# Graph attention, first layer: seven eighths of a unit's weights turned by VectorE in two-group instructions, one block by TensorE, and the output turned back in the second round

### What does this kernel compute?

```python
h = jnp.maximum(_layernorm(x), 0.0)
q, k, vv = per_head(h) * SCALE, per_head(x2), per_head(v)      # 8 x 4096 x 64
scores = jnp.einsum('hnd,hmd->hnm', q, k)
scores = jnp.where(adj > 0, scores, NEG_FILL)
attn = jax.nn.softmax(scores, axis=-1)
x = x + jnp.einsum('hnm,hmd->hnd', attn, vv)                   # heads side by side
# the second layer: graph attention on the result with W, a and the same adj
```

### What does the change do?

The flipped part grows from 768 to 896 columns, so that one block of 128 is left for TensorE and ScalarE. One flip now takes two groups, and waits for both. The sums of the rows for the denominator go through four small products with 32x32 output blocks in place of one product, a masking multiply and a reduction on VectorE. `turn_out` moves from the fourth round to the second; the 16 steps of `weigh` are now 2 steps in round 0 and 7 each in rounds 2 and 3.

```diff
--- before.py
+++ after.py
@@ -351,19 +351,19 @@
 
 
     G8 = 8
-    FLIP = 768
+    FLIP = 896
     JN = (QTR - FLIP) // P
     NB = FLIP // 32
     STEPS, FLIP_STEPS = BLK, NB // 2
     W = UNITS
     UP = 2 * GROUPS
-    stack2, stack4, pick = stacks
+    stack2, stack4 = stacks
     with ExitStack() as ctx:
         sb = lambda n, shape, dt: ctx.enter_context(nc.sbuf_tensor("b_" + n, shape, dt))
         z = sb("z", [P, 2, G8, QTR], F32)
         adj_sb = sb("adj", [P, 2, 4, QTR], I32)
         k_sb = sb("k", [P, 2, 4, 512], F32)
-        pt = sb("pt", [P, JN, G8 * P], F32)
+        pt = sb("pt", [P, 2, G8 * P], F32)
         q_sb = sb("q", [P, 2, SUB * P], F32)
         o_sb = sb("o_sb", [P, 2, SUB * P], F32)
         res = sb("res", [P, 2, SUB, P], F32)
@@ -371,9 +371,7 @@
         top = sb("top", [32, 4, 2], F32)
         nm = sb("nm", [P, 2, G8], F32)
         rs = sb("rs", [P, 2, G8], F32)
-        den = sb("den", [P, G8], F32)
-        rsum = sb("rsum", [P, SUB], F32)
-        rinv = sb("rinv", [P, SUB], F32)
+        rinv = sb("rinv", [P, 2, SUB], F32)
         s_ps = ctx.enter_context(nc.psum_tensor("b_s_ps", [P, 4, 512], F32))
         t_ps = ctx.enter_context(nc.psum_tensor("b_t_ps", [P, G8 * P], F32))
         o_ps = ctx.enter_context(nc.psum_tensor("b_o_ps", [P, 2, 512], F32))
@@ -631,8 +629,11 @@
                 pe.wait_ge(s["exp"], u.at(G8, G8 * du + G8))
                 if u.exists(du - 2):
                     pe.wait_ge(s["added"], u.at(1, du - 1))
-                pe.matmul(o_ps[:, sl, 384:384 + G8], stack4[:], rs[:, sl, :], start=True, stop=True,
-                          skip_group_check=True).then_inc(s["den"], 1)
+                for i in range(4):
+                    mm = pe.matmul(o_ps[32 * i:32 * i + 32, sl, 384:384 + SUB], stack4[:],
+                                   rs[:, sl].rearrange("p (s k) -> p s k", k=4)[:, :, i], start=True, stop=True,
+                                   tile_position=(0, 32 * i), skip_group_check=True)
+                mm.then_inc(s["den"], 1)
 
             def weigh(u, du, n):
 
@@ -675,19 +676,16 @@
                     scores(u, 2 * r)
                     scores(u, 2 * r + 1)
                     if r == 0:
-                        for n in range(FLIP_STEPS, FLIP_STEPS + 2):
+                        for n in range(FLIP_STEPS, STEPS):
                             weigh(u, -2, n)
                     if r == 1:
-                        for n in range(FLIP_STEPS + 2, STEPS):
-                            weigh(u, -2, n)
                         turn(u, -1, 0)
                         total(u, -1)
+                        turn_out(u, -2)
                     if r == 2:
-                        turn(u, -1, 1)
                         for n in range(FLIP_STEPS // 2):
                             weigh(u, -1, n)
                     if r == 3:
-                        turn_out(u, -2)
                         for n in range(FLIP_STEPS // 2, FLIP_STEPS):
                             weigh(u, -1, n)
 
@@ -737,11 +735,13 @@
                     accum_out=mx[:, sl, g:g + 1]).then_inc(s["masked"], 1)
 
             def flip(u, du, g):
+
                 if not u.exists(du):
                     return
                 sl = (u.j + du) % 2
-                dve.wait_ge(s["exp"], u.at(G8, G8 * du + g + 1))
-                nc.vector.transpose(z[:, sl, g, 0:FLIP], z[:, sl, g, 0:FLIP]).then_inc(s["flipped"], 1)
+                dve.wait_ge(s["exp"], u.at(G8, G8 * du + g + 2))
+                both = z[:, sl, g:g + 2, 0:FLIP]
+                nc.vector.transpose(both, both).then_inc(s["flipped"], 2)
 
             def add_up(u, du):
                 if not u.exists(du):
@@ -749,18 +749,13 @@
                 sl, parity = u.j % 2, ((u.j + du) % 4) // 2
                 dve.wait_ge(s["den"], u.at(1, du + 1))
                 dve.wait_ge(s["o_turned"], u.at(1, du + 1))
-                nc.vector.tensor_tensor(den[:], o_ps[:, sl, 384:384 + G8], pick[:], ALU.mult).then_inc(s["sums"], 1)
-                dve.wait_ge(s["sums"], u.at(3, 3 * du + 1))
-                nc.vector.tensor_reduce(rsum[:], den[:].rearrange("p (s g) -> p s g", s=SUB), AX.X, ALU.add)\
-                    .then_inc(s["sums"], 1)
-                dve.wait_ge(s["sums"], u.at(3, 3 * du + 2))
-                nc.vector.reciprocal(rinv[:], rsum[:]).then_inc(s["sums"], 1)
-                dve.wait_ge(s["sums"], u.at(3, 3 * du + 3))
+                nc.vector.reciprocal(rinv[:, sl], o_ps[:, sl, 384:384 + SUB]).then_inc(s["sums"], 1)
+                dve.wait_ge(s["sums"], u.at(1, du + 1))
                 dve.wait_ge(res_in[parity], u.loop * 4 + 16 * ((u.j + du) // 4 + 1))
                 for sub in range(SUB):
                     r = res[:, parity, sub, DH * sl:DH * sl + DH]
                     ins = nc.vector.scalar_tensor_tensor(
-                        out=r, in0=o_ps[:, sl, 256 + DH * sub:256 + DH * sub + DH], scalar=rinv[:, sub:sub + 1],
+                        out=r, in0=o_ps[:, sl, 256 + DH * sub:256 + DH * sub + DH], scalar=rinv[:, sl, sub:sub + 1],
                         in1=r, op0=ALU.mult, op1=ALU.add)
                 ins.then_inc(s["added"], 1)
 
@@ -768,8 +763,7 @@
                 for r in range(4):
                     masked(u, 2 * r)
                     masked(u, 2 * r + 1)
-                    for g in (2 * r, 2 * r + 1):
-                        flip(u, *((-1, g + 4) if r < 2 else (0, g - 4)))
+                    flip(u, *((-1, 2 * r + 4) if r < 2 else (0, 2 * r - 4)))
                     if r == 0:
                         make_mask(u)
                     if r == 3:
@@ -808,15 +802,10 @@
             def body(u):
                 exp(u, -1, 6)
                 exp(u, -1, 7)
+                copy_o(u)
                 copy_out(u, 0)
-                exp(u, 0, 0)
-                exp(u, 0, 1)
-                copy_o(u)
-                exp(u, 0, 2)
-                copy_out(u, 1)
-                exp(u, 0, 3)
-                exp(u, 0, 4)
-                exp(u, 0, 5)
+                for g in range(6):
+                    exp(u, 0, g)
 
             walk(act, body, 2)
 
...
```

More of the change, by code:

```diff
@@ L1189, in graph_layers @@
         stack2 = ctx.enter_context(nc.sbuf_tensor("stack2", [P, DH], F32))
-        stack4 = ctx.enter_context(nc.sbuf_tensor("stack4", [P, 4, 32], F32))
-        pick = ctx.enter_context(nc.sbuf_tensor("pick", [P, 2, 4], F32))
+        stack4 = ctx.enter_context(nc.sbuf_tensor("stack4", [P, 32], F32))
         f2 = ctx.enter_context(nc.sbuf_tensor("f2", [P, V_ALL], F32))
@@ L1208, in _ @@
                 n = 0
-                for tile in (ident, stack2, stack4, pick):
+                for tile in (ident, stack2, stack4):
                     nc.gpsimd.memset(tile[:], 0.0).then_inc(made, 1)
@@ L1213, in _ @@
                 for tile, shift, pattern, count in ((ident, P, [[-1, P]], 1), (stack2, DH, [[-1, DH]], 2),
-                                                    (stack4, 32, [[0, 4], [-1, 32]], 4)):
+                                                    (stack4, 32, [[-1, 32]], 4)):
                     for i in range(count):
@@ L1218, in _ @@
                         pool.wait_ge(made, n)
[L1219 to L1222, removed]
         idp = (ident, made)
@@ L1247, in graph_layers @@
             attend0(nc, x, x1_dram, v, v_sb, mask, early, early_loads, adj, x2t, q_dram, mask_dram, idp,
-                    (stack2, stack4[:].rearrange("p k r -> p (k r)"), pick[:].rearrange("p s g -> p (s g)")), sem)
+                    (stack2, stack4), sem)
             prepare1(nc, x1_dram, early, early_in, w_sb, w_in, a, v1_dram, v_sb, f1_dram, part_dram, f2, idp, sem,
```

### What does the profiler show before the change?

How to read it: one execution, slowest core, us unless ns; L and a number is a source line. 1 busy time by engine, 2 the same in 40 slices (tenths; PEclk the granted TensorE clock), 3 DMA queues, 4 the chain that set the end, 5 groups by cost and what they waited for, 6 DMA issues and landing times. The chain is left out here.

```text
span 4996.8 us, 142039 instructions
## 1 busy us (share of the span) xinstructions
PE 4795.4 (96%) x46338; PEld 2758.1 (55%) x46338; DVE 4659.4 (93%) x6650; ACT 3709.5 (74%) x5774; POOL 1253.0 (25%) x5139
## 2 busy tenths in 40 slices
PE   3899999999999999999987999999999999999999
PEld 1444444444444444444444666666666666666666
DVE  5999999999999999999878999999999999999997
ACT  2555566666666666666525999999999999999998
POOL 1555555555555555555400000000000000000000
PEclk7999999999999999999998999999999999999999
DMA  9777755233533335232333111231114121142120
GB/s 267 171 167 168 165 129 109 63 81 65 112 68 74 73 71 110 67 81 64 70 140 117 59 75 58 110 99 61 72 57 151 57 76 57 73 135 75 57 74 25
DMA packets 307149, 474.92 MB, mean 95 GB/s; under 512 B 87392, under 2 KB 186208, under 8 KB 288656
## 3 DMA queue, kind: packets, MB, share of 16 engines
q1 hardware_dynamic: 307088, 474.18, 35.7%
HBM read 406.52 MB, written 67.57 MB: 95 GB/s over the span
## 5 line engine op out<-in xcount | busy, mean ns | idle before, releaser
L789 ACT ACTIVATE b_z<-b_z,b_nm 128x1024 f32<-128x1024 f32 x1024 | 1168.8, 1142 | 708.8 <-POOLq L584 708.8
L734 DVE CUSTOM_DVE_ANT_0 b_z<-b_s_ps,mask 128x1024 f32<-128x1024 f32 x1024 | 1206.2, 1213 | 102.5 <-PE b_s_ps L607 96.1
L1147 ACT ACTIVATE d_z<-d_z,d_nm 128x1024 f32<-128x1024 f32 x1024 | 1187.3, 1159 | 21.9 <-DVE d_nm L1095 21.9
L607 PE MATMUL b_s_ps<-b_k,b_q 64*32 64x512 f32 x16384 | 1040.7, 604 | 103.5 <-DVE b_mx L734 66.3
L1167 ACT ACTIVATE d_pt<-d_t_ps 128x1024 f32<-128x1024 f32 x1024 | 1053.4, 1029 | 40.9 <-PE d_t_ps L999 40.9
L999 PE MATMUL d_t_ps<-ident,d_z 128*128 128x128 f32 x8192 | 1015.7, 277 | 0.4 <-ACT d_pt L1167 0.4
L1015 PE MATMUL d_o_ps<-d_pt,v 128*64 128x256 f32 x8192 | 997.5, 385 | 0.3 <-ACT d_pt L1167 0.2
L999 PEld LDWEIGHTS d_t_ps<-ident,d_z 128*128 128x128 f32 x8192 | 885.7, 141 | 167.0 <-ACT d_z L1147 77.9
L744 DVE STREAM_TRANSPOSE b_z<-b_z 128x768 f32<-128x768 f32 x1024 | 938.7, 955 | 1.8 <-ACT b_z L789 1.8
L1067 DVE SCALAR_TENSOR_TENSOR d_z<-d_f_low,f,d_f_bc 128x2048 f32<-128x2048 f32 (+1 forms) x256 | 736.9, 2879 | 1.5 <-DMA d_f_low<-f 1.5
L1085 DVE CUSTOM_DVE_ANT_0 d_z<-d_z,mask 128x2048 f32<-128x2048 f32 (+1 forms) x256 | 721.4, 2818 | 0.2 <-DVE d_z L1067 0.2
(11 more groups left out here) (92 smaller groups left out, 3257.7 us busy)
## 6 DMA issues: line engine op xcount, KB each, us to landing
mask<-masks SPq DMA_DIRECT2D x128, 1024.0 KB, 6.7
mask<-masks SPq DMA_DIRECT2D x384, 256.0 KB, 6.8
b_adj<-in_adj SPq DMA_DIRECT2D x128, 512.0 KB, 9.1
masks<-mask SPq DMA_DIRECT2D x128, 256.0 KB, 4.1
b_q<-queries SPq DMA_DIRECT2D x256, 64.0 KB, 2.6
d_f_bc<-f SPq DMA_DIRECT2D x8, 2048.0 KB, 7.1
d_f_low<-f SPq DMA_DIRECT2D x8, 1536.0 KB, 10.8
b_k<-in_x2t SPq DMA_DIRECT2D x16, 512.0 KB, 7.4
```

The costliest lines, as they stand in the source:

```text
L607: mm = pe.matmul(s_ps[32 * i:32 * i + 32, bank + j, :], q_sb[DH * j:DH * j + DH, h2, 32 * g:32 * g + 32], k_sb[DH * j:DH * j + DH, h2, i, ...
L734: nc.vector.tensor_tensor_reduce(out=z[:, sl, g, :], in0=s_ps[:, bank:bank + 2, :].rearrange("p b n -> p (b n)"), in1=mask[:, slot, g, :], ...
L789: nc.scalar.activation(z[:, sl, g, :], z[:, sl, g, :], ACT.Exp, bias=nm[:, sl, g:g + 1], accum_out=rs[:, sl, g:g + 1]).then_inc(s["exp"], 1)
L1147: nc.scalar.activation(zc, zc, ACT.Exp, bias=nm[:, v8:v8 + 1], accum_out=rs[:, v8, e:e + 1]).then_inc(s["exp"], 1)
```

### How fast was the old version?

| what | before |
|---|---|
| median of 3 runs | 5000.19 us (4998.08 to 5001.81) |
| profiled execution | 4998.68 us, span 4996.8 us |
| PE, DVE, ACT, POOL busy over the span | 96%, 93%, 74%, 25% |
| L744, flip of 128x768 | 1024 of them, 938.7 us busy, mean 955 ns |
| L752, L754, L757 in 800 to 1600 us | mean 127, 161, 166 ns |
| L702, conversion of the mask in 200 to 600 us | 20 of them, 45.0 us busy, mean 2251 ns |

### Faster or slower?

Change in run time: +0.86%.

The changed kernel takes 5044.51 us, median of four runs (5043.73 to 5050.77), against 5001.0 us (4998.08 to 5003.98) for the kernel before in the same comparison. The ratio is 1.0086, with a 95% interval of 1.0072 to 1.0099: slower by 0.9%. The profiled execution took 5050.77 us, the longest of the four, with a span of 5049.0 us, so the two profiles stand 52.2 us apart while the medians stand 43.5 us apart.

The account below looks back on a forecast made before the run. The prediction took a closed ring between VectorE and TensorE to bound the kernel: 8.5 + 0.1 + 3.2 + 1.9 + 3.2 + 1.35 = 18.25 us a unit. 96 x 0.3 + 32 x 0.15 = 34 us more gave 5033 us, range 4985 to 5062.

Parts of the forecast that it names:

- a pair of flips: On VectorE, one flip of two groups: 1.83 us at 768 columns, about 2.02 predicted at 896; four pairs add 0.76.
- the ring: VectorE and TensorE waiting for each other: flips, products, scores, products, scores to masking; 18.25 us a unit, 0.3 over before.
- An engine's share of busy time: Rivals in the experiments: VectorE as the fullest engine, or TensorE's own work, sets the unit; no chance given.
- TensorE's saving would turn into waiting for the flips: At the products on flipped columns: TensorE, relieved of about 1.0 us a unit, comes earlier and waits.
- The rival that the other small parts were to blame: Rival in the experiments: one of the smaller parts of the change slows the kernel; no chance given.
- the 32 units that also convert a mask: Units where VectorE also converts a mask: ring nearly closed already, so 0.15 us more each.
- the other 96 units: Units without mask conversion: 0.3 us more each from the ring.

### Why was the prediction right, and which term was mis-sized?

**Main cause: a ring between VectorE and TensorE that the wider flips close.** TensorE's products on flipped columns wait for the last flips of the previous unit; behind these products, in TensorE's order, stand the scores that VectorE masks next. Before, TensorE arrived at the products 0.47 us after the flips were done, and its own work, 798 of 800 us, set the unit. With 896 columns a pair of flips takes 2.04 us (1.83 for two single flips before), and each half of the products 3.24 us (2.81 before). TensorE, relieved of a block, arrives early, is idle for 0.82 us, and the sum flips, products, scores, products, scores, 18.24 us, becomes the unit, 0.3 us more than before.

The same work taken out at two places shows it. With one step of TensorE's products cut inside the ring the kernel took 5001.8 us and the unit 17.92; with the same step cut outside it, 5047.4 and 18.24. With VectorE's two flips inside the ring 0.27 us shorter each it took 4986.9 us; with the two outside it, 5038.1. An engine's share of busy time explains none of these pairs; the place does.

**Right:** that TensorE's saving would turn into waiting for the flips. The ring was summed to 18.25 us from durations of the kernel before, and the trace after shows 18.24 in three of four units. A pair of flips was put at 2.02 us and measured 2.04: with two of the four flips of a unit narrowed, those of 1792 columns took 2040 ns and those of 1536 columns 1773, 267 ns for 256 columns or 1.04 ns a column. The Trainium skill, "Vector Engine (DVE) Microarchitecture Reference", section 3.8, says that the transpose sustains one element per cycle and lane; at the 0.96 GHz that the Trainium skill, "VectorE: DVE Perf Modes", gives under Specifications this makes an estimate of 1.04 ns a column, and the trace agrees.

**Needed, though the forecast doesn't mention it:** putting `turn_out`, the turning back of the output, outside the ring. The sum has no term for it, rightly so, as the change moves it ahead of TensorE's wait for the flips. With it put back into the fourth round the kernel took 5114.2 us, and the unit grew from 18.24 to 18.82. The rival that the other small parts were to blame fell too: the pairing of the flips and the new denominators alone, with 768 columns, gave 4992.1 us, 0.9976 of the kernel before.

**Mis-sized:** the 32 units that also convert a mask. The prediction took 0.15 us for each, saying that the ring was nearly closed there already. Over 22 of them in the profiled executions the unit went from 20.49 to 21.23 us, 0.74 more. That makes 32 x 0.74 = 24 us in place of 5, while the other 96 units cost 30 us where 29 were forecast. The profiled execution of the changed kernel took 6.3 us more than the median; if the 96 units take 30 us in every run, the median's 43.5 us leave about 13 us for the units that convert a mask, an estimate. So this term is most of the 11.5 us by which the forecast of 5033 us lay under the measured 5044.5.

Two things are in it. The first is the ring, which was no nearer to closing there than elsewhere. Before, TensorE came to the products 0.44 us after the flips had ended (273.73 against 271.45 + 1.84), where it was 0.47 in the other units:

```profile
271.45 1.84 DVE L744 STREAM_TRANSPOSE b_z<-b_z 128x768 f32<-128x768 f32 x2
...
273.73 2.81 PE L657 MATMUL b_o_ps<-b_z,v 128*64 128x256 f32 x24
```

What held TensorE up in these units was another wait for VectorE, 1.81 us ahead of the scores of groups 4 and 5, behind the conversion. At full granted clock most of these units took 20.09 us before. With a step of products cut outside the ring they took 20.43 to 20.47 us at full clock, and TensorE waited for the flips as elsewhere:

```profile
279.46 3.24 PE L659 MATMUL b_o_ps<-b_z,v 128*64 128x256 f32 x28 [0.82 <-issue]
```

So the ring costs about 0.36 us there, not 0.15. The rest, about 0.38 us, goes along with a lower granted clock, which the prediction had not in view. The windows view for one such unit each, of the changed kernel and of the one with the step cut outside the ring (columns: window, us, busy us of PE, PEld, DVE, ACT and POOL, granted clock, DMA share, GB/s):

```profile
353.70:375.86 22.16, 19.67 (x220) 8.53 (x212) 19.85 (x25) 10.79 (x18) 11.27 (x40) 0.85 0.82 204
```

```profile
268.60:289.07 20.47, 16.75 (x220) 7.90 (x212) 19.85 (x25) 10.79 (x18) 11.15 (x40) 1.00 0.79 198
```

VectorE does the same 19.85 us of work in both; at a granted clock of 0.85 the unit is 1.7 us longer. In that slow unit TensorE came to the products 0.64 us after the flips had ended (365.10 against 362.42 + 2.04), so there its slowed scores set the time and not the flips. How much of the 0.74 us is clock in every run isn't settled: no run changed the clock alone. Nor does the granted clock of a unit give its time: at 0.92 five units of the kernel before took 21.45 to 21.86 us, 17 of the changed kernel 20.53 to 21.24, and all 22 with a step of products cut inside the ring 20.31 to 20.83.

### What carries over to other kernels?

When two engines are both nearly full, look for the ring: follow one unit from an instruction to the same instruction of the next through every wait in both engines' orders, and add up. A change that takes work off the fuller engine while it lengthens a stretch of the ring on the other can make the kernel slower, as here. Once the ring is closed, only what stands inside it is worth shortening, until another limit comes up; work that can't be dropped belongs in front of an engine's wait, where `turn_out` cost nothing. The sum has to be made for every stage of its own: the units that convert a mask had another wait and another clock. To find out where an instruction stands, cut the same amount at two places and compare.

### What was not expected of the hardware?

TensorE's clock fell to its lower level around pauses of about 2 us, and in more units after the change than before, though it made these pauses only a little longer. The timeline in a unit that converts a mask, before (two units), after, and with a step of products cut outside the ring:

```profile
270.54 2.24 PE L607 MATMUL b_s_ps<-b_k,b_q 64*32 64x512 f32 x32 [1.81 <-DVE b_mx L734]
...
310.73 3.57 PE L607 MATMUL b_s_ps<-b_k,b_q 64*32 64x512 f32 x32 [1.81 <-DVE b_mx L734]
```

```profile
361.50 3.67 PE L605 MATMUL b_s_ps<-b_k,b_q 64*32 64x512 f32 x32 [2.22 <-DVE b_mx L732]
...
362.42 2.04 DVE L744 STREAM_TRANSPOSE b_z<-b_z 128x1792 f32<-128x1792 f32 x1
...
365.10 4.40 PE L658 MATMUL b_o_ps<-b_z,v 128*64 128x256 f32 x28
```

```profile
276.40 2.24 PE L605 MATMUL b_s_ps<-b_k,b_q 64*32 64x512 f32 x32 [2.27 <-DVE b_mx L733]
```

After an idle time of 1.81 us the scores of two groups took 2.24 us in one unit and 3.57 in another; after 2.22 us of idle time they took 3.67 us, and the products 4.40 in place of 3.24. The windows view of the changed kernel gives a granted clock of 0.50, the lower level, for these scores:

```profile
361.50:365.10 3.60, 3.60 (x32) 0.69 (x33) 3.60 (x4) 2.38 (x4) 1.91 (x9) 0.50 0.97 264
```

With the step cut outside the ring the scores behind 2.27 us of idle time took 2.24 us, so the length of this one pause doesn't decide; what does stays open. Before, 5 of the 22 units had a granted clock of 0.92 and 17 had 1.00; after, none had 1.00: 17 had 0.92 and 5 had 0.85. The Trainium skill, "TensorE: Matmul & The Clock Gate", Part 1, says that the hardware gates the clock by how busy the engine has been, with 1.2 and 2.4 GHz as the two levels; the granted clock of 0.50 behind the 2.22 us of idle time agrees with it.
